# Two graph networks in one pipeline: statistics, maxima and output halves of the second network at other steps, and GpSimd's small operations ahead of a large pass

**Profile.** How to read it: one execution, slowest core, us unless ns; L and a number is a source line. 1 busy time by engine, 2 the same in 40 slices (tenths; PEclk the granted TensorE clock), 3 DMA queues, 4 the chain that set the end, 5 groups by cost and what they waited for, 6 DMA issues and landing times.

```text
span 2622.9 us, 48209 instructions
## 1 busy us (share of the span) xinstructions
PE 2426.1 (92%) x16007; PEld 1698.9 (65%) x16104; DVE 2071.6 (79%) x7192; ACT 2032.3 (77%) x4202; POOL 1682.2 (64%) x1617
## 2 busy tenths in 40 slices
PE   2799999999899999999999998999999999999962
PEld 2576766666666666666666666766666676666641
DVE  3777788878888888888887788888887888878753
ACT  2577778788787888878787888788887888788753
POOL 2356676567765676667765677656776667666762
PEclk7799999999999999999999999999999999999985
DMA  5111221123211222112221222112221122111211
GB/s 174 33 25 25 65 65 29 25 53 77 53 30 29 49 81 49 30 37 67 63 43 28 53 72 59 29 29 49 69 61 29 37 57 73 33 37 37 54 29 40
DMA packets 299273, 129.89 MB, mean 50 GB/s; under 512 B 210960, under 2 KB 297744, under 8 KB 299024
## 3 DMA queue, kind: packets, MB, share of 16 engines
q1 hardware_dynamic: 299024, 126.81, 20.2%
HBM read 59.66 MB, written 16.78 MB: 29 GB/s over the span
## 4 chain that ended last, share of the span: by engine, by line
PE 48%; ACT 20%; DVE 16%; POOL 9%; issue 5%; SPq 1%; DMA 1%; another core or an unknown queue 0%; POOLq 0%; DVEq 0%; ACTq 0%
PE psY L473 19%; PE psH L459 18%; ACT ghi L593 4%; PE psG L438 4%; DVE nhl L697 3%; ACT psH L593 3%; PE psG L459 2%; ACT rr L571 2%; DVE glo L713 2%; ACT e L585 2%; POOL ln L908 2%; DVE st L685 1%; PE psT L425 1%; DVE st L798 1%; ACT L593 1%
## 5 line engine op out<-in xcount | busy, mean ns | idle before, releaser
L473 PE MATMUL psY<-w2h,ghi 128*128 128x256 f16 x3072 | 838.6, 273 | 15.2 <-DVE rr L723 13.7
L473 PE MATMUL psY<-w2l,ghi 128*128 128x256 f16 x3072 | 838.4, 273 | 0.0
L473 PE MATMUL psY<-w2h,glo 128*128 128x256 f16 x3072 | 838.4, 273 | 0.0
L713 DVE TENSOR_TENSOR glo<-psH,ghi 128x512 f16<-128x512 f32 x672 | 459.9, 686 | 284.7 <-ACT psH L593 284.5
L593 ACT ACTIVATE ghi<-psH,b1col 128x512 f16<-128x512 f32 x672 | 464.6, 691 | 271.1 <-PE psH L459 269.6
L459 PE MATMUL psH<-hth,w1h 128*128 128x512 f16 x1344 | 510.7, 380 | 22.7 <-issue 13.4
L459 PE MATMUL psH<-htl,w1h 128*128 128x512 f16 x1344 | 510.4, 380 | 0.0
L459 PE MATMUL psH<-hth,w1l 128*128 128x512 f16 x1344 | 510.4, 380 | 0.0
L593 ACT ACTIVATE psH<-psH,b1col 128x512 f32<-128x512 f32 x672 | 446.1, 664 | 0.0
L473 PEld LDWEIGHTS psY<-w2h,ghi 128*128 128x128 f16 x3072 | 300.9, 98 | 112.5 <-issue 14.2
L473 PEld LDWEIGHTS psY<-w2l,ghi 128*128 128x128 f16 x3072 | 300.9, 98 | 105.3 <-issue 0.6
(11 more groups left out here) (107 smaller groups left out, 4801.1 us busy)
## 6 DMA issues: line engine op xcount, KB each, us to landing
xin<-in_x_dram SPq DMA_DIRECT2D x32, 512.0 KB, 3.7
x<-in_x_dram SPq DMA_DIRECT2D x32, 512.0 KB, 5.0
out_dram<-ob SPq DMA_DIRECT2D x32, 512.0 KB, 2.9
adjin<-in_adj_dram SPq DMA_DIRECT2D x32, 256.0 KB, 3.9
adj<-in_adj_dram SPq DMA_DIRECT2D x32, 256.0 KB, 3.1
glo<-in_L_gnn_W_dram SPq DMA_DIRECT2D x3, 1024.0 KB, 4.7
ghi<-in_L_gnn_W_dram SPq DMA_DIRECT2D x3, 1024.0 KB, 5.1
hth<-nhl SPq DMA_TRANSPOSE x96, 3.1
```

Source lines behind the costliest of these rows:

```text
L473: last = pe.matmul(psY[b // 2][:, b % 2 * D:(b % 2 + 1) * D], g[:, c, b * P:(b + 1) * P], w[:, l, c, :], start=(c == 0 and n == 0 and b % ...
L713: dve.tensor_tensor(glo[:, m, :], hid(it, k, m)[:], ghi[:, m, :], ALU.subtract).then_inc(g_ok, 1)
```

**Timings so far.**

| What | Value |
|---|---|
| Median of three runs | 2627.84 us |
| Profiled execution: its time, its span | 2625.04 us, 2622.9 us |
| Mean granted clock of TensorE | 0.971 |
| TensorE matmul busy | 2426.1 us (92%) |
| VectorE busy | 2071.6 us (79%) |
| ScalarE busy | 2032.3 us (77%) |
| GpSimd busy | 1682.2 us (64%) |
| Chain that ended last, by engine | PE 48%, ACT 20%, DVE 16%, POOL 9%, issue 5% |

**Reference program.**

```python
def L0(x, adj, ...):                     # three layers, x is (128, 128, 256)
    mask = adj.astype(f32) + eye(n) > 0
    for l in range(3):
        si, sj = x @ attn_w[l, :d], x @ attn_w[l, d:]
        scores = si[:, :, None] + sj[:, None, :] + attn_b[l]
        scores = where(scores >= 0, scores, 0.2 * scores)
        attn = softmax(where(mask, scores, -inf), axis=-1)
        h = layernorm(x + einsum('bij,bjd->bid', attn, x), g1[l], beta1[l])
        ff = gelu(h @ W1[l] + b1[l], approximate=False) @ W2[l] + b2[l]   # 256 -> 1024 -> 256
        x = layernorm(h + ff, g2[l], beta2[l])
    return x

def L1(x, adj, W, a1, a2):               # one attention layer
    h = einsum('bnf,of->bno', x, W)
    e = leaky_relu(h @ a1 + swapaxes(h @ a2, 1, 2), 0.2)
    attn = softmax(where(adj == 0, -1e9, e), axis=2)
    return elu(einsum('bnm,bmf->bnf', attn, x))

x = x + L0(maximum(_layernorm(x), 0), adj, ...)
x = x + L1(maximum(_layernorm(x), 0), adj, ...)
```

**Change tried.** On VectorE the maxima of the second network (phase 2) move from step 1, behind the mask and the psG statistics, to step 0, behind the score sums and ahead of glo of step 0. The statistics of x1 (phase 0) move from step 5 to step 4, the first half of ea thereby standing ahead of them in the list. The statistics of xin stay at step 5, but behind the second half of ea. On ScalarE the two halves of ob move from steps 3 and 5 to steps 4 and 6. On GpSimd the small operations inverse_std of both first normalisations move from the end of the window to a place ahead of the pass that makes x' (rr or xs, and x1), the second network's first. The block for mask1 only changes its place in the text, as no other block of step 3 runs in that phase behind it.

```diff
@@ -647,8 +647,8 @@
                     if step == 5 and has(it, k - 1):
                         act.wait_ge(ln2_small, stage(it, k - 1, 4, 4))
                         norm(rr, rr, ln2, ACT.Identity).then_inc(n2_ok, 1)
-                    if step in (3, 5) and phase == 0 and has_group(it, q - 1):
-                        half = int(step == 5)
+                    if step in (4, 6) and phase == 0 and has_group(it, q - 1):
+                        half = int(step == 6)
                         act.wait_ge(l_low, group(it, q - 1, 2, half + 1))
                         if half == 0 and (not isinstance(it, int) or it * SLOTS + q - 1 >= 2):
                             act.wait_ge(out_st[(q - 1) % 2], it * (16 * SLOTS // 2) + 16 * ((q - 1) // 2))
@@ -786,6 +786,9 @@
                     if step == 0 and has(it, k + 2):
                         score_half(it, k + 2, 0, q - (phase <= 1))
                         score_half(it, k + 2, 1, q - (phase <= 1))
+                    if step == 0 and l1 and phase == 2:
+                        dve.wait_ge(l_kink, group(it, q, 1, 1))
+                        scores_and_max(lrl, lv, lnmax).then_inc(l_max, 1)
                     if step == 1 and has(it, k + 2) and layer(k + 2) == 0:
                         g = (k + 2) // PER * SLOTS + (k + 2) % PER
                         dve.wait_ge(adj_in, group(it, g, 16, 16))
@@ -799,9 +802,6 @@
                         last.then_inc(y_ok, 1)
                         dve.wait_ge(y_ok, stage(it, k + 1, 2, 1))
                         mean_var(st1, mv1).then_inc(y_ok, 1)
-                    if step == 1 and l1 and phase == 2:
-                        dve.wait_ge(l_kink, group(it, q, 1, 1))
-                        scores_and_max(lrl, lv, lnmax).then_inc(l_max, 1)
                     if step == 1 and l1 and phase == 1:
                         second_half(it, k, q, 0)
                     if step == 2 and has(it, k + 2):
@@ -823,21 +823,6 @@
                         low_part(it, k + 1)
                     if step == 4 and crowded:
                         low_part(it, k + 1)
-                    if step == 3 and l1 and phase == 1:
-                        second_half(it, k, q, 1)
-                        dve.wait_ge(adj1_in, group(it, q, 16, 16))
-                        dve.tensor_scalar(mask1[:], adj1[:], 0.0, None, ALU.is_equal).then_inc(mask1_ok, 1)
-                    if step == 5 and l1 and phase == 0:
-                        dve.wait_ge(x_ok, stage(it, q // SLOTS * PER + 2 * SLOTS + q % SLOTS, 2, 2))
-                        stats(x1[q % SLOTS], st3, 0, GB).then_inc(l_stats, 1)
-                        dve.wait_ge(l_stats, group(it, q, 2, 1))
-                        mean_var(st3, mv3).then_inc(l_stats, 1)
-                    if step == 5 and has(it, k + 4) and layer(k + 4) == 0:
-                        g = (k + 4) // PER * SLOTS + (k + 4) % PER
-                        dve.wait_ge(x_in, group(it, g, 16, 16))
-                        stats(xin, st0, 0, GB).then_inc(p_stats, 1)
-                        dve.wait_ge(p_stats, group(it, g, 2, 1))
-                        mean_var(st0, mv0).then_inc(p_stats, 1)
                     if step in (3, 5) and phase == 0 and has_group(it, q - 1):
                         half = int(step == 5)
                         if half == 0:
@@ -851,6 +836,21 @@
                             last = dve.tensor_scalar(ea[:, b, :], (psT, psG[1])[half][:, b % 2 * D:(b % 2 + 1) * D],
                                                      lrinv[:, b:b + 1], 0.0, ALU.mult, ALU.min)
                         last.then_inc(l_low, 1)
+                    if step == 4 and l1 and phase == 0:
+                        dve.wait_ge(x_ok, stage(it, q // SLOTS * PER + 2 * SLOTS + q % SLOTS, 2, 2))
+                        stats(x1[q % SLOTS], st3, 0, GB).then_inc(l_stats, 1)
+                        dve.wait_ge(l_stats, group(it, q, 2, 1))
+                        mean_var(st3, mv3).then_inc(l_stats, 1)
+                    if step == 5 and has(it, k + 4) and layer(k + 4) == 0:
+                        g = (k + 4) // PER * SLOTS + (k + 4) % PER
+                        dve.wait_ge(x_in, group(it, g, 16, 16))
+                        stats(xin, st0, 0, GB).then_inc(p_stats, 1)
+                        dve.wait_ge(p_stats, group(it, g, 2, 1))
+                        mean_var(st0, mv0).then_inc(p_stats, 1)
+                    if step == 3 and l1 and phase == 1:
+                        second_half(it, k, q, 1)
+                        dve.wait_ge(adj1_in, group(it, q, 16, 16))
+                        dve.tensor_scalar(mask1[:], adj1[:], 0.0, None, ALU.is_equal).then_inc(mask1_ok, 1)
                     if step == 7 and has(it, k + 2):
                         dve.wait_ge(probs, stage(it, k + 2, 1, 1))
                         dve.wait_ge(pt_ps, stage(it, k + 2, 1, 1))
@@ -977,6 +977,15 @@
                     pool.wait_ge(rb_ok, stage(it, k + 1, 2, 1))
                     pool.tensor_tensor(rb[h][:], rb[h][:], rows[:, l, 1:2, :].broadcast_to((P, GB, D)),
                                        ALU.add).then_inc(rb_ok, 1)
+                if l1 and phase == 0:
+                    pool.wait_ge(l_stats, group(it, q, 2, 2))
+                    inverse_std(mv3, ln3, l_small, lambda j: group(it, q, 4, j))
+                if has(it, k + 4) and layer(k + 4) == 0:
+                    g = (k + 4) // PER * SLOTS + (k + 4) % PER
+                    pool.wait_ge(p_stats, group(it, g, 2, 2))
+                    if not isinstance(it, int) or it * SLOTS + g >= 1:
+                        pool.wait_ge(relu_ok, group(it, g, 1, 0))
+                    inverse_std(mv0, ln0, p_small, lambda j: group(it, g, 4, j))
                 if has(it, k - 1):
                     l, s = layer(k - 1), (k - 1) % SLOTS
                     pool.wait_ge(n2_ok, stage(it, k - 1, 1, 1))
@@ -987,15 +996,6 @@
                         g = (k - 1) // PER * SLOTS + s
                         pool.wait_ge(x1_ok, group(it, g, 1, 1))
                         pool.tensor_tensor(x1[s][:], x1[s][:], rr[:], ALU.add).then_inc(x_ok, 1)
-                if has(it, k + 4) and layer(k + 4) == 0:
-                    g = (k + 4) // PER * SLOTS + (k + 4) % PER
-                    pool.wait_ge(p_stats, group(it, g, 2, 2))
-                    if not isinstance(it, int) or it * SLOTS + g >= 1:
-                        pool.wait_ge(relu_ok, group(it, g, 1, 0))
-                    inverse_std(mv0, ln0, p_small, lambda j: group(it, g, 4, j))
-                if l1 and phase == 0:
-                    pool.wait_ge(l_stats, group(it, q, 2, 2))
-                    inverse_std(mv3, ln3, l_small, lambda j: group(it, q, 4, j))
 
             walk(pool, window)
```

**Effect.** The edit hardly moved the run time (-0.43%).

The changed kernel takes 2616.76 us (median of five runs, 2615.50 to 2616.96), against 2627.84 us for the kernel before: 11 us less, a ratio of 0.9957 with a 95% interval of 0.9942 to 0.9971. It is faster, by 11 us where 23 us were forecast. The profiled execution has a span of 2614.8 us.

What follows compares the result with a forecast made beforehand. TensorE was taken to bound the kernel between 150 and 2520 us; 13 + 12 + 1 - 3 = 23 us off 2627.8 us gave about 2605 us, between 2588 and 2622.

Steps and rivals of the forecast that it cites:

- the maxima: VectorE, second network's lnmax at step 0: 13 us won of TensorE's 15.1 us of waits.
- the small operations: GpSimd's ln ahead of the rr and x1 passes, ready about 4.7 us sooner: 12 us won on TensorE.
- the later halves: ScalarE does a gelu where it waited for ea: 1 us won on TensorE's path.
- new waits: TensorE's waits from a later glo and later statistics at step 1: 3 us lost.
- The strongest opposing case: VectorE held for the kink: glo and yb 1 to 1.5 us late, 32 stages; about 2640 us; slower: 0.08.

**Why the forecast had the direction right and the size wrong.**

The forecast was 13 us from the maxima, 12 us from the small operations, 1 us from the later halves, less 3 us for new waits: 23 us. Measured were 11 us. The direction held and the sum did not. Added one after the other, the parts brought 19 us (the maxima), -8 us (the later halves) and 0.5 us (the small operations), by the medians. What each set of parts does, as a ratio to the kernel before (the halves with the statistics of x1 and xin that moved with them):

| Parts of the change in the kernel | Ratio | 95% interval | Time |
|---|---|---|---|
| Maxima at step 0 | 0.9921 | 0.9906 to 0.9935 | 2609.8 us |
| Small operations first | 1.0101 | 1.0084 to 1.0117 | 2657.5 us |
| Maxima and halves | 0.9950 | 0.9935 to 0.9965 | 2617.3 us |
| Maxima and small operations | 1.0005 | 0.9996 to 1.0014 | 2632.6 us |
| All three (the change) | 0.9957 | 0.9942 to 0.9971 | 2616.8 us |
| All three, x1 pass in the next window | 0.9852 | 0.9836 to 0.9868 | 2591.9 us |

**Main cause.** The gain that is left comes from the maxima, and the rest of what was expected went into a collision between GpSimd and VectorE. The small operations in front push GpSimd's two large passes, the one that makes rr and the one that adds it to x1 (2.35 and 2.41 us), under VectorE's score sums on xs, each of which reads two tensors in SBUF. A sum that starts under a pass ends with it, in up to 2.6 us instead of 0.41. The time so lost rose from 31 to 84 us, and TensorE then waits 22.8 and 12.5 us at the score rows, where the kernel before had no such waits after the start. That held sums cost time was shown by moving one pass: with the x1 pass put into GpSimd's next window, beside glo and statistics that read PSUM, and with no work left out, the kernel took 2591.9 us, 25 us less than the changed one. That move also freed 28 us of held sums that the kernel before had, so the added part has no price of its own.

**The maxima: right, and more than forecast.** Taking them ahead of glo, mask, statistics and mv was put at 13 us of TensorE's 15.1 us of waits. Alone it brought a ratio of 0.9921, 0.79% of 2628 us or about 21 us (19 us by the medians, 15 us between the profiled executions). The waits for lnmax vanished whole. The other waits do not explain the rest: the one for rr shrank from 13.7 to 10.9 us, but those for pts at psT grew from 2.6 to 8.2 us. Without this surplus the sum would have come out lower still, so the right direction owes something to luck. The strongest opposing case, VectorE held for the kink so that glo and yb come late, did not occur: TensorE's waits for glo were 1.2 us. With the small operations early, though, a smaller cost of the same kind shows: the maxima take away 30.8 us of waits for lnmax, and TensorE's waits at the score rows, whose mask then stands behind the maxima, are 30.1 us instead of 13.9 us.

**The small operations: this step failed.** The forecast counted 12 us for them. It saw that ln would be ready almost 5 us sooner and that ScalarE's 62 us of waits for it, ahead of xs and hl, would go. They did, down to about 3 us, and TensorE's waits for pts at psG and for rr, of which it had counted 12 us, fell by 12.7 us between 150 and 2520 us with this move alone. Yet the move wins nothing: alone it costs 29 us, with the maxima at work 23 us (2632.6 against 2609.8 us), and with maxima and halves at work it changes nothing that can be measured (2616.8 against 2617.3 us). The step had priced who waits for the ln operations, but not where the passes behind them would then run, and took GpSimd to be free to run beside VectorE. Against the 3 us that it set aside for all new waits stand the 35.3 us at the score rows.

**The halves: sign depends on the company.** They were put at 1 us. ScalarE's waits for ea fell from 63.2 to 19.9 us. The move of ob's halves, with the statistics, changed sign with its surroundings. With the small operations late, it cost about 8 us (2617.3 against 2609.8 us): VectorE came to hl before it was ready, the sums on hl fell under two other passes (703 ns on average instead of 499), and TensorE's waits for rr rose from 10.9 to 35.8 us. With the small operations early it saved 13 us by the ratios and 16 us by the medians (2616.8 against 2632.6 us): hl was ready in either case and its sums took 482 and 492 ns, so this harm was absent, and psG's 11.9 us of waits for pts were gone. The sums on xs were held longer, 84 us against 73, and what makes up the saving beyond the 11.9 us was not found. So each of the two mends part of the other's harm, and no price of one alone forecasts both.

What stays open is how the 29 us of the small operations alone divide: the waits for lnmax rose by 15.7 us and those for the mask by 8.5 us, but those for pts and rr fell by 12.7 us, and no run took them apart. Nor was the move of the halves run without the early maxima.

**What to carry to other kernels.**

Before moving work on GpSimd, ask what VectorE does at the new time, and whether those instructions read two tensors in SBUF; put large GpSimd passes beside VectorE work that reads PSUM or only one tensor in SBUF. Such a collision hides in busy time, so compare an operation's mean with its median and its longest, before and after. Try the parts of a change alone and in pairs: here one of three parts alone was faster than all three together.

**What the runs showed of the hardware.**

- A score sum on VectorE (0.41 us) took 2.15 us and 2.56 us when it started under a GpSimd pass over 128x1024 f32, and ended 0.28 us after it. Two passes in a row held one sum each, not all eight: where the first pass gave way to the second, one sum came to its end and the next was held.
- It goes by operands, not by load. In the changed kernel the median of glo with an input in psH is 0.68 us and that of the statistics of x1, whose one input is in SBUF, 0.41 us, whether they start under such a pass or not (186 of 672 and 60 of 128 do).
- Other VectorE operations with two inputs in SBUF are held too: the mask, 0.68 us, took 2.59 us under the moved x1 pass, and the subtraction that makes the low half of nhl, 1.2 us, took up to 2.97 us in the kernel before and in the changed one. The time over 1.2 us is 33 us in all before and 27 us after.
- The hold is nearly one-sided here: the x1 pass took 2.41 us over the held sums and 2.35 us beside statistics.
- Moving the x1 pass alone was worth 25 us (2616.8 to 2591.9 us), more than any wait of TensorE on the list of the kernel before, whose largest between 150 and 2520 us was 15.1 us. By its ratio of 0.9852 the kernel with all the moves is 39 us faster than the one before (1.48% of 2628 us).
